# Shared expert by half batch with standing weights, a router matmul of its own, row normalisation on ScalarE, and a last tile that is routed alone

## The diff under test

- Gate and up are two products per half batch: `w_route` is the stationary operand and the four tiles' 512 columns stream past it, so that the result is already transposed. The transpose of the activation and its copy go; tanh and the two operations of the activation run once per half batch on 512 columns, and the four down products run together.
- The router is a product of its own with 16 columns per tile. The choice of experts runs once per half batch from its bank, with fewer and longer operations.
- ScalarE normalises each row (scale and bias per row); VectorE then multiplies and adds the modulation for two tiles at a time. Before, VectorE did both in two operations per tile.
- The second half of the keys goes to another bank after the values, and only the third group of logits waits for it.
- In the last half batch three tiles are routed first and the last tile by itself. The order of all four lists changes with this.

The diff, cut to its core (in the lists of the batch loop, old lines are mostly left out):

```diff
+        UNITS = (0, 2), (2, 2), (4, 2), (6, 1), (7, 1)
+        LAST = HALVES - 1
+        PARTS = [[(0, GROUP, g, g + 1)] for g in range(LAST)]
+        PARTS += [[(0, GROUP - 1, LAST, HALVES + 1), (GROUP - 1, 1, HALVES + 1, HALVES)]]
+        PART_NO = {(g, n): LAST if g == LAST and n == 0 else g + n for g in range(HALVES) for n in range(len(PARTS[g]))}
...
             for b in range(B):
-                rsqrt(b, 1, NORMED[1])
+                pool.tensor_tensor(wsd_gated[:, b % 2, :], wsd_sb[:], mbc(b, GB), ALU.mult)\
+                    .then_inc(S["wsd_ready"], 1)
                 if b > 0:
                     pool.wait_ge(S["slots_ready"], b * GPB)
...
+                    for j in range(GROUP, TPB):
+                        scatter(j)
                 if b + 1 < B:
                     norms_ahead(b + 1)
...
+                    rsqrt(b, 2, NORMED[2])
+                    pool.wait_ge(S["slots_ready"], b * GPB + 1)
+                    scatter(0)
+                    scatter(1)
+                    rsqrt(b + 1, 1, NORMED[1])
+                    scatter(2)
+                    scatter(3)
+            pool.wait_ge(S["slots_ready"], LAST)
+            scatter(0)
+            scatter(1)
+            rsqrt(B - 1, 2, NORMED[2])
+            scatter(2)
+            scatter(3)
+            pool.wait_ge(S["slots_ready"], LAST + 1)
+            for j in range(GROUP, TPB - 1):
                 scatter(j)
+            pool.wait_ge(S["slots_ready"], LAST + 2)
+            scatter(TPB - 1)
...
+            def normalise(b, j):
+                act.wait_ge(S["nmr_ready"], spread_no(b, 0 if j < 2 else 1 if j < TPB - 1 else 2))
+                u = [u for u, (first, n) in enumerate(UNITS) if first <= j < first + n][0]
+                if unit_no(b, u) >= 2:
+                    act.wait_ge(S["h_ready"], unit_no(b, u) - 1)
+                act.activation(normed[:, unit_no(b, u) % 2, j - UNITS[u][0], :], xcols(b * TPB + j), ACT.Identity,
+                               scale=rstd[:, j:j + 1], bias=nmr[:, j:j + 1]).then_inc(S["xn_ready"], 1)
+            def h_copy(b, j):
+                t = b * TPB + j
+                g, i = divmod(t, GROUP)
+                act.wait_ge(S["tr_ps"], t + 1)
+                if g >= 2:
+                    act.wait_ge(S["gu_ps"], g - 1)
+                copy(ht_g[g % 2][:, :, i * P:(i + 1) * P], bank[0][:, 0:D].rearrange("p (c n) -> p c n", c=C))\
+                    .then_inc(S["tr_sb"], 1)
+            def tanh(g):
+                act.wait_ge(S["gate_ps"], g + 1)
+                act.activation(sg[:].rearrange("p k n -> p (k n)"), bank[1][:], ACT.Tanh, scale=0.5)\
                     .then_inc(S["tanh_ready"], 1)
...
             def at_exp(b, g):
                 act.wait_ge(S["at_sub"], b * (HG + 1) + g + 1)
...
             def second_keys(b, heads):
                 for i in heads:
-                    last = act.activation(kt_bd[:, 1, i, :], bank[4][:, 2 * P:3 * P], ACT.Copy,
+                    last = act.activation(kt_bd[:, 1, i, :], bank[6][:, 2 * P:3 * P], ACT.Copy,
                                           scale=own_rows[:, i:i + 1])
                 if i == CH - 1:
                     last.then_inc(S["at_qs"], 1)
...
+            normalise(0, 0)
+            normalise(0, 1)
             for b in range(B):
...
+                before, first = b * GPB - 1, b * GPB
                 act.wait_ge(S["at_q"], b + 1)
                 copy(qt[:].rearrange("p c n -> p (c n)"), bank[4][:, 0:D]).then_inc(S["at_qs"], 1)
-                second_keys(b, range(0, 3))
                 if b > 0:
...
+                    h_copy(b - 1, 7)
                 act.wait_ge(S["at_v"], b + 1)
                 copy(v_aug[:, :, 0:DH], bank[6][:, 0:D].rearrange("p (h s) -> p h s", s=DH))\
                     .then_inc(S["at_vs"], 1)
-                tanh(b, 1)
+                h_copy(b, 0)
+                second_keys(b, range(CH))
+                normalise(b, 2)
+                normalise(b, 3)
+                at_exp(b, 0)
                 if b > 0:
-                    act_copy(b, 1)
+                    tanh(before)
+                at_exp(b, 1)
+                at_probs(b, 0)
                 h_copy(b, 1)
...
+                at_exp(b, 2)
+                at_probs(b, 1)
                 h_copy(b, 2)
...
                 at_exp(b, 3)
                 at_exp(b, 4)
                 at_probs(b, 2)
-                tanh(b, 4)
+                h_copy(b, 3)
                 at_probs(b, 3)
                 at_probs(b, 4)
-                act_copy(b, 4)
+                normalise(b, 4)
+                normalise(b, 5)
+                normalise(b, 6)
                 h_copy(b, 4)
-                tanh(b, 5)
                 act.wait_ge(S["at_ot"], b + 1)
                 copy(o_t[:].rearrange("p c n -> p (c n)"), bank[6][:, 0:D]).then_inc(S["at_ots"], 1)
...
-                                   (wq_sb, 1, bank[4][:, P:2 * P], None), (wk_sb, 1, bank[4][:, 2 * P:3 * P], "at_q")):
+                                   (wq_sb, 1, bank[4][:, P:2 * P], "at_q")):
                     for k in range(C):
                         last = mm(o, w[:, k, c * P:(c + 1) * P], at_ht[:, k, :], start=(k == 0), stop=(k == C - 1))
                     if s:
                         last.then_inc(S[s], 1)
                 for k in range(C):
-                    last = mm(bank[6][:, 0:D], at_ht[:, k, :], wv_sb[:, k, :], start=(k == 0), stop=(k == C - 1))
+                    mm(bank[6][:, 0:D], at_ht[:, k, :], wv_sb[:, k, :], start=(k == 0), stop=(k == C - 1))
+                for k in range(C):
+                    last = mm(bank[6][:, 2 * P:3 * P], wk_sb[:, k, P:2 * P], at_ht[:, k, :], start=(k == 0),
+                              stop=(k == C - 1))
                 last.then_inc(S["at_v"], 1)
...
+                if g == 2:
...
             def tr(b, j):
-                pe.wait_ge(S["h_ready"], b * TPB + j + 1)
+                t = b * TPB + j
+                u = [u for u, (first, n) in enumerate(UNITS) if first <= j < first + n][0]
+                pe.wait_ge(S["h_ready"], unit_no(b, u) + 1)
+                if t > 0:
+                    pe.wait_ge(S["tr_sb"], t)
                 for k in range(C):
                     last = transpose(bank[0][:, k * P:(k + 1) * P], h_sb[:, j, k * P:(k + 1) * P])
                 last.then_inc(S["tr_ps"], 1)
...
+            def router(b, j):
+                t = b * TPB + j
+                g, i = divmod(t, GROUP)
+                pe.wait_ge(S["tr_sb"], t + 1)
+                if g > 0 and i == 0:
+                    pe.wait_ge(S["rank_read"], g)
+                if t == TILES - 1:
+                    pe.wait_ge(S["rank_read"], LAST + 1)
                 for k in range(C):
...
+                    last = mm(bank[3][:, i * NE:(i + 1) * NE], ht_g[g % 2][:, k, i * P:(i + 1) * P],
+                              w_route[:, k, 0:NE], start=(k == 0), stop=(k == C - 1))
+                last.then_inc(S["rt_ps"], 1)
+            def gate_up(g):
+                pe.wait_ge(S["tr_sb"], (g + 1) * GROUP)
+                if g > 0:
+                    pe.wait_ge(S["y_added"], 2 * g)
+                for half, s in enumerate(("gate_ps", "gu_ps")):
+                    for k in range(C):
+                        last = mm(bank[1 + half][:], w_route[:, k, NE + half * M:NE + (half + 1) * M],
+                                  ht_g[g % 2][:, k, :], start=(k == 0), stop=(k == C - 1))
+                    last.then_inc(S[s], 1)
+            def down(g):
+                b = g // GPB
+                pe.wait_ge(S["act_ready"], g + 1)
+                pe.wait_ge(S["wsd_ready"], b + 1)
+                for i in range(GROUP):
+                    last = mm(bank[1 + i // 2][:, i % 2 * D:(i % 2 + 1) * D], act_t[:, i, :], wsd_gated[:, b % 2, :],
+                              start=True, stop=True)
+                    if i % 2 == 1:
+                        last.then_inc(S["y_ps"], 1)
...
             for b in range(B):
-                if b > 0:
-                    gate_up(b, 0, b == 0)
+                before, first = b * GPB - 1, b * GPB
                 at_qkv(b)
                 if b > 0:
-                    act_tr(b, 0, b == 0)
+                    tr(b - 1, 7)
                 tr(b, 0)
                 if b > 0:
-                    down(b, 0, b == 0)
-                gate_up(b, 1, b == 0)
+                    router(b - 1, 7)
                 at_sinks(b)
                 at_logits(b, 0)
                 at_logits(b, 1)
                 if b > 0:
...
+                    gate_up(before)
+                    rank(before)
                 at_logits(b, 2)
                 pe.wait_ge(S["at_vs"], b + 1)
                 at_probs_t(b, 0)
...
+                router(b, 0)
+                tr(b, 1)
                 at_logits(b, 3)
                 at_probs_t(b, 1)
-                act_tr(b, 3, b == 0)
+                if b > 0:
+                    down(before)
+                router(b, 1)
+                tr(b, 2)
```

(154 more changed lines are left out.)

277 lines of the change are left out of this document (47 added, 230 removed).

## What the kernel has to compute

```python
# x: (4, 1024, 256) f32; sa, ca, ga, sb, cb, gb: rows of silu(c) @ wmod, one set per batch
h = layernorm(x) * (1 + ca) + sa
x = x + ga * attention(h)          # 16 heads, 4 sinks + window of 128 keys, causal against the last rows
h = layernorm(x) * (1 + cb) + sb   # (4096, 256)
shared = silu(h @ ws_gate) * (h @ ws_up) @ ws_down
scores = sigmoid(h @ gate_w.T)                       # 16 experts
w, idx = top_k(scores, 2); w = 2.5 * w / (w.sum() + 1e-20)
routed = sum over k of w[k] * (silu(h @ w_gate[idx[k]]) * (h @ w_up[idx[k]]) @ w_down[idx[k]])
x = x + gb * (routed + shared)
```

## The kernel as it stood

| | before |
|---|---|
| median of three | 384.07 us (380.73 to 384.53) |
| profiled execution, its own time | 381.78 us |
| span of its profile | 379.8 us |
| busy: TensorE matmul / weight load | 285.8 us (75%) / 220.0 us (58%) |
| busy: VectorE / ScalarE / GpSimd | 241.3 us (64%) / 163.5 us (43%) / 179.4 us (47%) |
| mean granted TensorE clock | 0.879 of 2.4 GHz |
| setup, loop over batches, routing tables and pads, expert tiles and the rest | about 0 to 50, 50 to 203, 203 to 224, 224 to 380 us |

### Its profile

One profiled execution on the slowest core, in us unless ns is written; L12 is line 12 of the kernel. 1 busy time (PEld: TensorE's weight loads), 2 busy tenths in 40 slices (PEclk: granted clock), 3 DMA queues, 4 the chain that ended last, 5 costly groups with the idle time before them and its releaser, 6 DMA issues.

```text
span 379.8 us, 6030 instructions
## 1 busy us (share of the span) xinstructions
PE 285.8 (75%) x1661; PEld 220.0 (58%) x1662; DVE 241.3 (64%) x927; ACT 163.5 (43%) x489; POOL 179.4 (47%) x225
## 2 busy tenths in 40 slices
PE   2968899877975988697982139899999999997200
PEld 2534567545854575455751039788888888785100
DVE  0573877979796898949577205444446677774851
ACT  1020571246223452247220126555666777775430
POOL 4410100726355272706237503556555877777661
PEclk9985998989898999969786558999999999999755
DMA  8973699512111020202104933455457888884794
GB/s 273 322 245 152 189 295 302 126 36 70 43 47 67 27 86 16 97 0 71 43 28 143 234 114 97 140 168 154 149 177 232 259 271 268 265 261 145 244 302 141
DMA packets 41217, 59.79 MB, mean 157 GB/s; under 512 B 5128, under 2 KB 29916, under 8 KB 41184
## 3 DMA queue, kind: packets, MB, share of 16 engines
q1 hardware_dynamic: 33200, 38.86, 35.3%
q0 software_dynamic: 6528, 17.90, 13.2%
q10 hardware_dynamic: 1456, 2.65, 2.4%
HBM read 33.57 MB, written 25.80 MB: 156 GB/s over the span
## 4 chain that ended last, share of the span: by engine, by line
issue 43%; PE 28%; SPq 10%; DMA 9%; DVE 4%; ACT 2%; another core or an unknown queue 1%; ACTq 1%; POOL 0%; POOLq 0%; DVEq 0%
PE bank L1081 13%; PE bank L1089 5%; DMA p_win<-slots 4%; PE bank L773 4%; SPq L379 3%; SPq L386 2%; DMA wmod_sb<-in_L_wmod_dram 2%; DMA w_gu<-ys 2%; PE bank L802 1%; SPq L326 1%; SPq L381 1%; PE bank L851 1%; DMA ys<-pt_win,row_i 1%; PE bank L824 1%; PE bank L791 1%
## 5 line engine op out<-in xcount | busy, mean ns | idle before, releaser
L564 POOL DMA_INDIRECT ys<-pt_win,row_i x72 | 69.7, 968 | 59.7 <-DVE pt_win L1511 46.0
L526 POOL DMA_INDIRECT slots<-h_sb,slot_i x64 | 62.8, 981 | 48.8 <-DVE slot_i L1277 32.2
L1081 PE MATMUL bank<-ht,w_now 128*128 128x128 f32 x576 | 78.2, 280 | 0.9 <-ACT ht L590 0.9
L1081 PEld LDWEIGHTS bank<-ht,w_now 128*128 128x128 f32 x576 | 71.8, 196 | 1.7 <-ACT ht L590 1.6
L1503 DVE TENSOR_TENSOR act_t<-bank,sg 128x128 f32<-128x128 f32 x72 | 21.0, 291 | 54.8 <-ACT sg L724 37.2
L954 PE MATMUL bank<-w_route,ht 128*128 128x272 f32 x128 | 41.9, 455 | 15.9 <-ACT ht L590 9.7
L773 PE MATMUL bank<-ident,p_win 128*128 128x128 f32 x208 | 38.6, 281 | 15.2 <-DMA p_win<-slots 13.5
L590 ACT ACTIVATE ht<-bank 128x256 f32<-128x256 f32 x104 | 39.6, 380 | 22.8 <-PE bank L773 18.3
L1089 PE MATMUL bank<-w_dn,act_t 128*128 x144 | 44.4, 391 | 3.6 <-DVE act_t L1503 3.5
L590 ACT ACTIVATE w_now<-w_gu 128x512 f32 x73 | 45.6, 625 | 1.6 <-issue 1.4
L773 PEld LDWEIGHTS bank<-ident,p_win 128*128 128x128 f32 x208 | 27.5, 143 | 31.6 <-DMA p_win<-slots 17.5
(11 more groups left out here) (236 smaller groups left out, 484.8 us busy)
## 6 DMA issues: line engine op xcount, KB each, us to landing
p_win<-slots SPq DMA_DIRECT2D x72, 129.0 KB
xs<-in_L_attn_x_dram SPq DMA_DIRECT2D x4, 1024.0 KB, 9.8
wmod_sb<-ys SPq DMA_DIRECT2D x12, 256.0 KB
slots<-pads SPq DMA_DIRECT2D x20, 129.0 KB
out_dram<-xs SPq DMA_DIRECT2D x20, 128.0 KB
mod_bc<-mod_rows_out SPq DMA_DIRECT2D x4, 512.0 KB, 5.7
w_dn<-in_L_ffn_w_down_dram SPq DMA_DIRECT2D x1, 2048.0 KB, 14.1
h_sb<-ys SPq DMA_DIRECT2D x8, 256.0 KB
```

Of the source, the lines that this page charges most:

```text
L526: pool.indirect_dma_start(out=slots, out_offset=bass.IndirectOffsetOnAxis(ap=slot_i[:, k, j:j + 1], axis=0), in_=h_sb[:, j, :], in_offset= ...
L564: pool.indirect_dma_start(out=ys, out_offset=bass.IndirectOffsetOnAxis(ap=row_i[:, col:col + 1], axis=0), in_=y_sb[:, k, :], in_offset=Non ...
L1081: last = mm(bank[2 + k % 2][:, half * P:(half + 1) * P], w_now[:, k % 2, c, half * M:(half + 1) * M], ht[:, k, c, :], start=(c == 0), stop ...
```

## Forecast, written ahead of the run

The prediction took VectorE to set the pace in the batch loop at least as much as TensorE. From 384 us it took 9 us for the loop and 2 us for earlier counts, giving about 373 us, range 363 to 386.

## Measured

Change in run time: +11.5%.

The changed kernel takes 427.11 us (median of ten runs, 425.87 to 428.55) where the kernel before takes 384.07 us: the ratio is 1.1145, with a 95% interval of 1.1112 to 1.1177. The forecast was 373 us.

What follows compares the result with a forecast made beforehand.

Steps and rivals of the forecast that it cites:

- VectorE sets the pace, and of 24 us saved there 8 to 10 reach the end: Loop over batches: VectorE paces at least as much as TensorE; 3 us saved per half batch, 24 us over eight halves.
- TensorE's work hardly moves: Loop over batches: per half batch, eight 272-column products (2.7 us) become four of 512 (2.6 us); loop floor about 125 us.
- The strongest way to the other side: Loop: attention, transpose bank and scatters meet in coarser lumps; 2 to 3 us stalls per batch, 391 us; slower over 1%: 0.15.
- The last tile routed alone brings the counts 2 us earlier, and the pads stay as long: After the loop: counts about 2 us earlier than 205.30 us; the pads' 13.01 us in their queue stays.

## Afterwards

### Why the prediction was wrong

The step that failed is the gain: of 24 us of VectorE work that it took to be saved, 8 to 10 were to reach the end. The new stalls, which the prediction left to a side case at 2 to 3 us a batch, took more than all of it. The main cause of the slowdown is that the new lists make VectorE wait for GpSimd's scatters, and put a stall of ScalarE beside the scatters just ahead of TensorE's value products. It was shown by taking it away in steps. The changed kernel stands at 1.1145 of the time before (427.1 us against 384.1). With two row buffers, so that VectorE needn't wait for the scatters, its ratio is 1.0478 (median 407.7 us). With the last counts also moved ahead of the last long product it is at 1.0273. With eight scatters per batch also held until ScalarE has finished the attention's copies it is at 0.9917 (0.9874 to 0.9959), 392.3 us beside 406.3 us without that on the same chip. The two steps that concern scatters are 6.7 and 3.6 points, the counts 2.1 (the first two steps compare ratios of separate measurements, the middle one on two chips). Together they take away all of the loss and a little more. How scatters stop ScalarE stays open.

- **VectorE sets the pace, and of 24 us saved there 8 to 10 reach the end.** This step failed, in size and in principle. VectorE's busy time in the loop fell by 12.2 us (121.69 to 109.52), half the estimate, which among other things counted eight long operations for a batch's modulation, where there are six long and four short ones. And with all three hold-ups gone, only about 3 us of it reach the end: the ratio of 0.9917 is 3.3 us (1.6 to 5.0) of 395.8 on that chip. An engine that is busy 18.3 of 20 us in one window isn't therefore the one that everything waits for; the waits that set the time went through all four lists.
- **TensorE's work hardly moves.** Right for the work, wrong for the time. Its sum for a half batch, 2.7 us of products before against 2.6 after, counts half of the records: the traces hold two for each product, so its own prices give 5.3 against 5.1 us, and at full clock 4.6 against 3.6 us were measured (four times 1.16, and 3.60). At full clock a batch's shared expert and router take about 15.1 us after (two times 3.60 for gate and up, eight times 0.51 for the router, two times 1.89 for down) against 16.4 us before (eight times 1.16, 0.27 and 0.62). But TensorE was busy 25.7 us longer in the loop, while the granted clock fell from 0.91 to 0.81. The value products, untouched by the change, ran at 0.50 and took 7.0 us in three of the four batches, where 3.75 to 4.37 us were usual. Gaps are part of it: products that nobody reads, put into them, brought the mean clock from 0.835 to 0.872 and the kernel from a ratio of 1.1145 to 1.0841. They are not all: with no gap ahead the clock still fell from 1.00 to 0.50 inside the value products, which then took 5.5 us.
- **The strongest way to the other side: coarser lumps, one transpose bank and the scatters that free the row buffers, 2 to 3 us of new stalls in each of four batches, 391 us.** The mechanism was right and the size was off: 13.7 and 12.9 us in the two middle batches, 4.3 us in the first and 16.5 us from the start of the last to the counts. Its links lie in a row. GpSimd issues scatters only after rsqrts that wait for VectorE's last statistics, VectorE waits 3.0 and 2.3 us for them, the place step and the router stand behind VectorE, ScalarE stands still for 2.1 to 3.6 us a batch, and TensorE then runs its next 12 us mostly at half clock (value products 6.9 us at 0.50, gate and up 4.7 us at 0.75). The prediction priced the waits one by one and left out the clock behind a wait.
- **The last tile routed alone brings the counts 2 us earlier, and the pads stay as long.** The opposite: from the last batch's attention output (225.12 us) to the last place step (251.64 us) it takes 26.5 us where it took 16.7 us (187.25 to 203.91). The last counts stood behind gate and up products of 6.39 us. The pads' eight transfers took 6.64 us instead of 13.01, so that was wrong too; from the counts to the end it is 172.6 us instead of 174.5, so about 2 us came back.

### What to carry to other kernels

Where engines follow fixed lists, price a reordering along one full turn of the loop: for every buffer, who frees it, what stands ahead of that in the freer's own list, and what that waits for. A small product that another engine waits for (a rank, a count) belongs ahead of a long one that nobody waits for yet. And a gap on TensorE costs more than its length if what follows it runs at half clock; the kernel before had a longer gap, 4.09 us, that cost little behind it (below).

### What the hardware showed that was not expected

- ScalarE stood still while GpSimd issued scatters, with no wait that the profile knows, and with eight scatters held back until it was done no such stall was left in the loop. The kernel before had it as well, 13.2 us in its loop against 9.2 us after, and longer at one time, 5.68 us, but ahead of the copy of the queries:

```profile
119.08 0.38 ACT L590 ACTIVATE qt<-bank 128x256 f32<-128x256 f32 x1 [5.68 <-remote]
```

  There TensorE idled 4.09 us, and its next product of 272 columns took 2.18 us instead of 1.16; four products later it was at its usual time. What ScalarE lacks in these stretches was not found. Nor is it a transfer of code: the only DMA packets in this stretch, and in one of 2.49 us after the change, are those of the scatters.
- The 32 value products are back to back on TensorE and yet stayed at a granted clock of 0.50 for all of 6.9 us when a gap of 2.74 us came shortly before them. With dense work before them they ran at 1.00 for all of 3.7 us in one batch of the kernel before; with eight scatters held back they began at 1.00 and ended at 0.50. The Trainium skill (TensorE: Matmul & The Clock Gate, Part 1) says of the clock that "the default state is throttled, and activity releases the throttle". The gap of 2.74 us and the 0.50 behind it agree with it. The fall inside products that follow one another without a pause, no run here explains.
